# Two loads of second-layer weights moved in the DMA order, and the first layer's x laid out by the host

### What does this kernel compute?

```python
# layer 0
a = layer_norm(ctx, gamma, beta)
Q, K, V = x @ Wq.T, a @ Wk.T, a @ Wv.T            # 16 heads
x = x + tanh(gate) * (softmax(Q K^T * scale) V) @ Wo.T
# layer 1
q, k, v = layer_norm(x) @ q_w + q_b, ctx @ k_w + k_b, ctx @ v_w + v_b
h = x + (softmax(q k^T * scale) v) @ cproj_w + cproj_b
return h + gelu(layer_norm(h) @ fc_w + fc_b) @ proj_w + proj_b
```

### Which lines change?

SyncE loads the query weights of the second layer at the end of slot 13 instead of the start of slot 14, and the value weights at the end of slot 14, behind the copies of q and k, instead of in the middle, ahead of them. The host passes a second layout of x with channels on the partitions; in the first layer it is loaded and read directly where the transposes' result was, and the transposes of the first layer are gone. SyncE no longer waits for the mask ahead of a k copy, and in the first layer it loads the next x once both parts of the last one are made.

```diff
+        x_any = sb("x_in", [128, D])
+        x_in, x_cols = x_any[0:T, :], x_any[:, 0:C * T].rearrange("p (c t) -> p c t", c=C)
...
+        def xT_from(n):
+
+            return x_cols if n.layer == 0 else side[:, 0:C * T].rearrange("p (c t) -> p c t", c=C)
...
             def load_x(n, m):
 
-                at_least(sp, xT_made, n.n + 1)
-                if m.layer == 1:
+                if n.layer == 0:
+                    at_least(sp, xT_done, n.n + 1)
+                else:
+                    at_least(sp, xT_made, n.b + 1)
+                if m.layer == 0:
+                    sp.dma_start(x_cols[:, :, :], a["xT"][bass.ds(m.b, 1), :, :, :].rearrange("o p c t -> p (o c) t")).then_inc(x_loaded, 16)
+                else:
                     at_least(sp, x_stored, 16 * (m.b + 1))
-                sp.dma_start(x_in[:, :], row3(a["x"] if m.layer == 0 else hidden, m.b)).then_inc(x_loaded, 16)
+                    sp.dma_start(x_in, row3(hidden, m.b)).then_inc(x_loaded, 16)
...
-                if s.at == 14:
-                    weights(1, "q")
                 if m.real:
                     load_x(n, m)
-                if n.real:
-                    at_least(sp, mask_ready, n.n)
                 if s.real:
                     stack_k(s, G - 1)
...
                 if s.at == 14:
                     weights(1, "k")
-                    weights(1, "v")
...
                     stack_q(n)
                     for g in range(G - 1):
                         stack_k(n, g)
+                if s.at == 13:
+                    weights(1, "q")
+                if s.at == 14:
+                    weights(1, "v")
...
                     if n.real and h == XT_AT:
-                        act.wait_ge(xT_made, n.n + 1)
+                        if n.layer == 0:
+                            act.wait_ge(x_loaded, 16 * (n.n + 1))
+                        else:
+                            act.wait_ge(xT_made, n.b + 1)
                         at_least(act, q_made, n.n)
-                        act.copy(xT_hi[:, :, :], side[:, 0:C * T].rearrange("p (c t) -> p c t", c=C)).then_inc(xT_hi_done, 1)
+                        act.copy(xT_hi[:, :, :], xT_from(n)).then_inc(xT_hi_done, 1)
...
-                        dve.tensor_tensor(xT_lo[:, :, :], side[:, 0:C * T].rearrange("p (c t) -> p c t", c=C), xT_hi[:, :, :].bitcast(F32), ALU.subtract).then_inc(xT_done, 1)
+                        dve.tensor_tensor(xT_lo[:, :, :], xT_from(n), xT_hi[:, :, :].bitcast(F32), ALU.subtract).then_inc(xT_done, 1)
...
-                    if n.real and h == XT_AT:
-                        if n.layer == 0:
-                            pe.wait_ge(x_loaded, 16 * (n.n + 1))
-                        else:
-                            pe.wait_ge(x_ready, n.b + 1)
+                    if n.real and n.layer == 1 and h == XT_AT:
+                        pe.wait_ge(x_ready, n.b + 1)
...
                             pe.wait_ge(ctx_scaled, KT * (n.n + 1))
-                            pe.wait_ge(xT_done, n.n + 1)
+                            at_least(pe, qT_done, n.n)
```

More of the change, by code:

```diff
@@ L196, in attention_layers @@
         ctx_cols = ctx_any[:, 0:C * SP].rearrange("p (c s) -> p c s", c=C)
-        x_in = sb("x_in", [T, D])
+        x_any = sb("x_in", [128, D])
+        x_in, x_cols = x_any[0:T, :], x_any[:, 0:C * T].rearrange("p (c t) -> p c t", c=C)
         ctx_st, ctx_mv = sb("ctx_st", [KR, KT, 6]), sb("ctx_mv", [KR, KT, 2])
@@ L430, in body @@
                     pool.wait_ge(x_scaled, m.b + 1)
-                    pool.tensor_tensor(x_in[:, :], x_in[:, :], ln1_g[:, :], ALU.mult).then_inc(x_weighted, 1)
+                    pool.tensor_tensor(x_in, x_in, ln1_g[:, :], ALU.mult).then_inc(x_weighted, 1)
                     pool.wait_ge(x_weighted, m.b + 1)
-                    pool.tensor_tensor(x_in[:, :], x_in[:, :], ln1_b[:, :], ALU.add).then_inc(x_ready, 1)
+                    pool.tensor_tensor(x_in, x_in, ln1_b[:, :], ALU.add).then_inc(x_ready, 1)
                 if s.at == NS - 2:
@@ L644, in body @@
                             dve.wait_ge(x_loaded, 16 * (m.n + 1))
-                            dve.bn_stats(x_st[:, :], x_in[:, :]).then_inc(x_stats, 1)
+                            dve.bn_stats(x_st[:, :], x_in).then_inc(x_stats, 1)
                         if h == X_AGGR_AT:
@@ L649, in body @@
                             dve.wait_ge(x_rstd, m.b + 1)
-                            dve.tensor_scalar(x_in[:, :], x_in[:, :], x_mv[:, 0:1], x_rs[:, 0:1], ALU.subtract, ALU.mult).then_inc(x_scaled, 1)
+                            dve.tensor_scalar(x_in, x_in, x_mv[:, 0:1], x_rs[:, 0:1], ALU.subtract, ALU.mult).then_inc(x_scaled, 1)
                     if (s.at, h - 1) in SPLIT_AT:
@@ L1172 @@
     named = {
-        "x": x, "ctx": ctx.reshape(B, KT, KR, D), "ctxT": ctx.transpose(0, 2, 1).reshape(B, C, 128, SP), "mask": np.asarray(mask_BxS2_bf1).view(np.uint8),
+        "x": x, "xT": np.asarray(x).reshape(B, T, C, 128).transpose(0, 3, 2, 1), "ctx": ctx.reshape(B, KT, KR, D), "ctxT": ctx.transpose(0, 2, 1).reshape(B, C, 128, SP), "mask": np.asarray(mask_BxS2_bf1).view(np.uint8),
         "w0q": by_dim(np.asarray(w[l0 + "Wq"]).T), "w0k": by_dim(np.asarray(w[l0 + "Wk"]).T), "w0v": np.asarray(w[l0 + "Wv"]).T,
```

### What does the profiler show before the change?

One profiled execution on the slowest core, in us unless ns is written; L12 is line 12 of the kernel. 1 busy time (PEld: TensorE's weight loads), 2 busy tenths in 40 slices (PEclk: granted clock), 3 DMA queues, 4 the chain that ended last, 5 costly groups with the idle time before them and its releaser, 6 DMA issues. The chain is left out here.

```text
span 1462.4 us, 32669 instructions
## 1 busy us (share of the span) xinstructions
PE 1408.9 (96%) x10688; PEld 1229.8 (84%) x10688; DVE 903.3 (62%) x2844; ACT 883.1 (60%) x2219; POOL 255.8 (17%) x291
## 2 busy tenths in 40 slices
PE   4899999999999997999999999999998899999998
PEld 4788888888888886788888888888887699999998
DVE  4677777777777774777777776677768444132311
ACT  3677777777767774776666666666666543232322
POOL 2222222222222222111122212111111101010100
PEclk9999999999999998999999999999999799999999
DMA  7876777777777777678777787678778260202010
GB/s 175 154 123 117 116 124 121 122 121 122 122 122 120 121 144 159 132 125 131 126 118 120 140 131 135 117 123 126 127 139 146 64 192 1 69 0 67 0 46 23
DMA packets 113086, 163.76 MB, mean 112 GB/s; under 512 B 14590, under 2 KB 84222, under 8 KB 113022
## 3 DMA queue, kind: packets, MB, share of 16 engines
q1 hardware_dynamic: 113022, 162.93, 62.4%
HBM read 62.23 MB, written 9.83 MB: 49 GB/s over the span
## 5 line engine op out<-in xcount | busy, mean ns | idle before, releaser
L465 ACT ACTIVATE p<-p,p_min 100x361 f32<-100x361 f32 x512 | 306.4, 598 | 211.3 <-DVE p_min L570 207.2
L570 DVE CUSTOM_DVE_ANT_0 p<-scores,mask_add 100x361 f32<-100x361 f32 x512 | 264.8, 517 | 9.2 <-PE scores L735 9.2
L520 ACT COPY pT<-turned 121x300 f32<-121x300 f32 x512 | 208.3, 407 | 86.2 <-PE turned L792 85.3
L792 PEld LDWEIGHTS turned<-ident,p 100*121 100x121 f32 x1536 | 224.0, 187 | 43.2 <-issue 14.0
L792 PE MATMUL turned<-ident,p 100*121 100x100 f32 x1536 | 253.3, 274 | 5.4 <-DVE p L630 4.6
L548 DVE RECIPROCAL p_rec<-p_sum 100x1 f32<-100x1 f32 x512 | 82.2, 161 | 279.6 <-PE scores L735 260.3
L630 DVE TENSOR_SCALAR p<-p,p_rec 100x361 f32<-100x361 f32 x512 | 237.4, 464 | 0.3
L735 PE MATMUL scores<-k_st,q_st 96*100 96x362 f32 x512 | 200.4, 391 | 13.1 <-issue 10.8
L676 PE MATMUL work<-turned_hi,wk_hi 128*128 128x362 f32 x512 | 170.1, 332 | 1.4 <-POOL turned_lo L406 1.4
L676 PE MATMUL work<-turned_lo,wk_hi 128*128 128x362 f32 x512 | 169.7, 331 | 0.0
L676 PE MATMUL work<-turned_hi,wk_lo 128*128 128x362 f32 x512 | 168.7, 330 | 0.0
(11 more groups left out here) (165 smaller groups left out, 2816.5 us busy)
## 6 DMA issues: line engine op xcount, KB each, us to landing
k_st<-kT_hi SPq DMA_DIRECT2D x256, 181.0 KB, 5.9
k_st<-kT_lo SPq DMA_DIRECT2D x128, 181.0 KB, 7.2
q_st<-qT_hi SPq DMA_DIRECT2D x64, 200.0 KB, 5.2
ctx_in<-in_ctx SPq DMA_DIRECT2D x16, 726.0 KB
ctx_in<-in_ctxT SPq DMA_DIRECT2D x16, 726.0 KB
q_st<-qT_lo SPq DMA_DIRECT2D x32, 200.0 KB, 5.2
hidden<-x_out SPq DMA_DIRECT2D x32, 200.0 KB
stage<-in_fc_w SPq DMA_DIRECT2D x8, 512.0 KB, 6.8
```

The source lines that it names most:

```text
L465: act.activation(p[:, h % 4, 0:S], p[:, h % 4, 0:S], ACT.Exp, bias=p_min[:, h % 4:h % 4 + 1], scale=-1.0, accum_out=p_sum[:, h % 4:h % 4 + ...
L520: act.copy(pT[:, g % 2, :, j, :], turned[0:KR, hh % 2, 0:KT * T].rearrange("p (k t) -> p k t", k=KT)).then_inc(pT_done, 1)
L570: dve.tensor_tensor_reduce(out=p[:, h % 4, 0:S], in0=scores[0:T, h % 2, 0:S], in1=mask_add[:, s.odd, :], scale=-SCALE, scalar=BIG, op0=ALU ...
L792: last = pe.transpose(turned[0:KR, hh % 2, k * T:(k + 1) * T], p[:, hh % 4, k * KR:(k + 1) * KR], ident[0:T, 0:T])
```

### How long did it take before?

| what | value |
|---|---|
| time, median of 3 | 1469.94 us |
| the profiled execution's own time / span | 1464.22 / 1462.4 us |
| mean granted TensorE clock | 0.984 |
| PE busy | 1408.9 us (96%) |
| PE weight loads busy | 1229.8 us (84%) |
| DVE busy | 903.3 us (62%) |
| ACT busy | 883.1 us (60%) |
| POOL busy | 255.8 us (17%) |
| DMA moved | 163.76 MB, mean 112 GB/s |
| longest wait of PE: first x at the start | 14.1 us |
| second longest: a score, released by nothing shown | 10.0 us |

### What did the forecast say?

TensorE was taken to bound both attention layers, except for a hole at the change of layer. The terms 10.0 + 2.5 + 5.3 + 0.5 - 2 gave 16.3 us, from 1469.9 to about 1454 us, range 1447 to 1462.

### Did it help?

New time over old: 0.9863, so faster.

The changed kernel takes 1448.07 us (median of 4 runs, 1447.16 to 1453.32); the kernel before took 1469.48 us (median of 4 runs, 1466.3 to 1471.74) beside it. The ratio is 0.9863, with a 95% interval of 0.9833 to 0.9893, so the drop is between 16 and 25 us. The two profiled executions differ by 16.3 us (spans 1462.4 and 1446.1 us).

A forecast was written before the change was run, and what follows sets the result against it.

The forecast's parts named there:

- The hole of 10.0 us and 2.5 us of clock behind it: At the change of layer: copying q and k before the value load removes nearly all 9.99 us idle; full clock returns 2.5 us.
- 2 us against it, for value weights that come late: In slot 15: value weights leave near 570 us, ScalarE splits them near 577, and the softmax is held up, costing 2 us.
- 0.35 us for each of 15 first-layer samples, 5.3 us: First layer: taking four transposes of x per sample off TensorE saves 0.35 us for each of 15 samples, 5.3 us.
- 0.5 us at the start: At the kernel's start: ScalarE no longer waits for the transposes of x, saving 0.5 us.
- 1475 us if the value load landed some 15 us after it was wanted and stalled ScalarE: Slot 15: late value load and x and k copies stall ScalarE, clock falls, gain is lost: 1475 us; slower given 0.03.

### Why was the prediction right, and where its sizes were off?

The forecast was 1454 us, 1447 to 1462, and the measured 1448.07 us lies near its lower end. The main cause was named rightly: SyncE issues DMAs in order and stood in a wait for a staging buffer, with the copies of q and k behind it. With the value load alone moved behind the copies, the kernel took 1456.53 us beside 1468.0, and TensorE's idle time ahead of the first score of slot 15, in which the last sample of the first layer is scored, fell from 9.99 to 0.61 us. With that load put back in front in the changed kernel, 8.79 us of idle time and 10.2 us of the time came back.

**The hole of 10.0 us and 2.5 us of clock behind it.** Right. Nothing of the hole is left in the changed kernel, whose granted clock is 1.00 from 568 to 590 us, where it was 0.57 and then 0.79. The copies of q and k were expected to land before 568 us; the last piece that the first score needs landed at 562.54 in the changed kernel, where it had landed at 577.3 and the score had started at 577.40. The Trainium skill ("TensorE: Matmul & The Clock Gate", Part 1) says that the idle state is the throttled one, at half rate, and that activity releases it; the trace agrees, with 0.50 inside the hole. The step left one thing out: it laid the hole to the wait alone. With the wait kept and 15/16 of the value weights left out, 7.35 us of the hole stayed; with the wait gone and the whole megabyte issued directly ahead of the copies, 2.46 us. So the wait is about three quarters of the hole, and the megabyte in front of the copies the rest, as far as one run of each can tell. The Trainium skill ("DMA: Bandwidth & Descriptors", Anatomy of one DMA — SWDGE (gpsimd) path) says that the DMA engines do not wait on semaphores and puts any such wait on the issuing sequencer, ahead of dispatch. It says so where it describes GpSimd's path; SyncE's trace agrees, with nothing issued from 551.25 to 559.17 us in the kernel before and a DMA share of 0.08 between 556 and 559.

**2 us against it, for value weights that come late.** Too large. The changed kernel's ScalarE waits for them once, 0.66 us:

```profile
577.71 1.05 ACT L461 CAST wv_hi<-stage 128x1024 fp32r<-128x1024 f32 x1 [0.66 <-DMA stage<-in_w1v]
```

TensorE is idle for 2.01 of 10.30 us there, and was for 1.51 of 11.87 before: in both kernels VectorE is busy for the whole of that stretch with the splits of the key and value weights on top of its usual work. So the late weights can have cost 0.5 us. Net, the stretch between two samples in which the layer changes became 11.82 us shorter, 11.46 of it by the loads and 0.36 by the x part, where these three terms gave 10.0 + 2.5 - 2 = 10.5.

**0.35 us for each of 15 first-layer samples, 5.3 us.** Right. The distance between two samples went from 34.97 to about 34.6 us, 5.08 us over 14 of them, or 0.36 each. The transposes' busy time was 0.51 us a sample, but they overlap: the instruction behind them started 0.35 us after the first of the four. Reading x from SBUF instead of PSUM cost next to nothing: the 12 casts of ScalarE in 400 us took 516 ns each instead of 492, VectorE's subtraction 570 ns in both.

**0.5 us at the start.** Right where it was read: the first transposes of the context start at 16.56 instead of 17.09 us. But the start holds more than that, and differs from run to run. Take as its end the transposes of q for the second sample. In five traced kernels whose code up to there is that of the kernel before, they came at 63.33, 65.81, 67.14, 67.21 and 69.17 us; in three with the new x layout at 63.66, 63.69 and 64.30. The spread goes with the clock. From the first transposes of the context to the first record of a full clock, together with the recorded stretches at 0.50 behind it, it is 9.7, 17.2, 19.8, 18.0 and 22.7 us in the five, in the same order, and 13.7, 14.6 and 15.0 in the three. (TensorE's matmuls follow each other at the slower pace before that first record; the last section shows them.)

This is also where the forecast and the time part. The sum of the terms was 16.3 us, and the profiled pair differs by 16.3 us; the medians differ by 21.4. That the pair met the sum is luck: its start gave nothing (63.33 and 63.66 us), and behind the start the changed kernel was 16.6 us shorter. The profiled execution of the kernel before had the earliest start of the five, 3.2 us ahead of their mean (66.5), and took 1464.22 us where its other runs have a median of 1469.48. So two terms were mis-sized, the change of layer by about 1 us and the start: the mean of the new starts is 63.9 us, 2.6 us ahead of the old ones instead of 0.5. Together with the 16.6 us that makes 19.2 of the 21.4, and the rest is within the interval of 16 to 25 us. Whether the x layout makes the start shorter, or the clock in three and five traces happened to, was not settled. With the x part alone the kernel took 1459.93 us beside 1468.0, 8 us, with an interval of 5 to 9 that holds the 5.8 us of the forecast as well.

**1475 us if the value load landed some 15 us after it was wanted and stalled ScalarE.** It did not come to that: the second half of the load landed at 577.63 us, and ScalarE had waited 0.66 us for it.

The early query load and the dropped wait for the mask did next to nothing. The changed kernel with the value load in front still has both, and its distance between the two samples at the change of layer is 46.85 us, beside 47.00 with the x part alone.

### What carries over to other kernels?

Where one engine issues all DMAs in order, look for a wait of a transfer that nobody needs soon, standing in front of transfers that somebody needs at once. Its sign is a low DMA share, then a full one while the compute engines stand. Move the patient transfer behind the urgent ones, or make its buffer free sooner: here both closed the hole, for 11.5 us (1468.0 to 1456.53) and 9.2 us (to 1458.84). What is taken off a saturated engine pays by the spacing of its instructions, not by their busy time: 0.36 us here, where the starts were 0.35 us apart in all and the busy time was 0.51 us. And before a single pair of profiles is trusted to a few microseconds, compare how far each has come at the end of its start: here 5.8 us lay between the earliest and the latest of five kernels with the same code there.

### What did the runs show of the hardware?

At the start of a kernel TensorE can run at half rate in a window for which the profile shows a granted clock of 1.00. These are the same two microseconds of two kernels that have the same code at that point, first the kernel before and then the one with the value load alone moved. TensorE is busy throughout at a granted clock of 1.00 in both, with 14 matmuls in one and 7 in the other:

```profile
24.50:26.50 2.00, 2.00 (x14) 2.00 (x13) 0.64 (x2) 1.41 (x2) 1.84 (x3) 1.00 0.31 70
```

```profile
24.50:26.50 2.00, 2.00 (x7) 2.00 (x8) 0.21 (x1) 0.70 (x2) 1.84 (x3) 1.00 0.42 97
```

Two 128x362 matmuls of one key product follow each other after 0.17 us in the first:

```profile
25.24 0.33 PE L676 MATMUL work<-turned_hi,wk_hi 128*128 128x362 f32 x1
25.41 0.33 PE L676 MATMUL work<-turned_lo,wk_hi 128*128 128x362 f32 x1
```

In the second they follow after 0.3 us, and take 0.51 us instead of 0.33:

```profile
25.55 0.51 PE L677 MATMUL work<-turned_hi,wk_hi 128*128 128x362 f32 x1
25.86 0.51 PE L677 MATMUL work<-turned_lo,wk_hi 128*128 128x362 f32 x1
```

The slower pace is that of the lower clock of 1.2 GHz. The changed kernel has a stretch at a recorded clock of 0.50 with the same matmul, and there they too follow each other after 0.3 us:

```profile
41.00:43.40 2.40, 2.40 (x8) 2.40 (x9) 0.54 (x2) 1.14 (x4) 0.00 (x0) 0.50 1.13 133
...
41.32 0.51 PE L688 MATMUL work<-turned_hi,wk_hi 128*128 128x362 f32 x1
41.62 0.51 PE L688 MATMUL work<-turned_lo,wk_hi 128*128 128x362 f32 x1
```

The 1.00 at the start is no measurement. The first record of the clock in the trace lies at 23.35 us in the first kernel and at 33.85 us in the second, both records of a full clock, and the window view counts a time without a record as full. The spacing of one matmul shape tells the clock where no record does. How long this slow first part lasts differs between executions: the transposes of q for the first sample come at 32.99 us in the first kernel and at 36.85 in the second. Why it ends when it does stays open.
